# Transposing 23 token tiles with TensorE instead of with a transposing DMA

### What does this kernel compute?

```python
# L0_attn_x is (4, 8192, 1024), SHIFTS = (-32, -16, -4, -1, 1, 4, 16, 32)
def attn(x, gate_W, value_W, gamma, beta):
    v = jnp.einsum('bld,ed->ble', x, value_W)
    stacked = jnp.stack([v] + [jnp.roll(v, -s, axis=1) for s in SHIFTS], axis=2)
    gates = jax.nn.sigmoid(jnp.einsum('bld,ed->ble', x, gate_W)).reshape(B, L, 9, D)
    out = jnp.sum(stacked * gates, axis=2)
    return layernorm(out) * gamma + beta
x = x + layernorm(attn(layernorm(x), ...))
x = x + layernorm(ffn(layernorm(x), ...))   # quantised linear, depthwise conv of 3, silu, quantised linear
```

### What does the change do?

For the 23 later tiles the row-wise tile is loaded from `x1_dram` into a buffer of the `vr` ring, TensorE transposes it in eight 128x128 pieces ahead of a step of the joint between two groups, and ScalarE copies the result from PSUM to `x1T`, as for the first ten tiles. The first six tiles of a group are transposed before gate steps 2 to 7 of the last round of the group before, the other two before the first two value steps of their own group. The transposing loads and their semaphores go. The ring's order of users now holds both kinds.

```diff
+for _g in range(1, 4):
+    for _i, _k in enumerate(V_POS[_g]):
+        _s = G_STEP[_g - 1, NJ - 1, _i + 2] if _i < 6 else USTART[10 * _g] + _i - 6
+        TP_BEFORE.setdefault(_s, []).append(_k)
...
-VR_USER = [s for s in G_NUM if STEPS[s][2] or STEPS[s][4] not in IN_PLACE_TILES]
-VR_NUM = {s: m for m, s in enumerate(VR_USER)}
+VR_USER = []
+VR_NUM = {}
+for _s in range(NS):
+    for _k in TP_BEFORE.get(_s, ()):
+        if _k >= NSTART:
+            VR_NUM["t", _k] = len(VR_USER)
+            VR_USER.append(("t", _k))
+    if STEPS[_s][0] == "g" and (STEPS[_s][2] or STEPS[_s][4] not in IN_PLACE_TILES):
+        VR_NUM["g", _s] = len(VR_USER)
+        VR_USER.append(("g", _s))
...
+    def vr_free(m):
+
+        kind, at = VR_USER[m]
+        return (s_mm, tiles_done(at)) if kind == "t" else (s_prod, STEPS[at][6] + 1)
...
             def load_v(s):
-                if s in VR_NUM:
+                for k in TP_BEFORE.get(s, ()):
+                    if k >= NSTART:
+                        m = VR_NUM["t", k]
+                        E.wait_ge(*vr_free(m - 6))
+                        E.wait_ge(s_x1s, 16 * (k - NSTART + 1))
+                        E.dma_start(out=vr[:, m % 6, :], in_=x1_d[V_ORDER[k]]).then_inc(s_vld[m % 6], 16)
+                if ("g", s) in VR_NUM:
...
                     if m >= 6:
-                        E.wait_ge(s_prod, STEPS[VR_USER[m - 6]][6] + 1)
+                        E.wait_ge(*vr_free(m - 6))
...
-                for g in range(1, 4):
-                    for i, k in enumerate(V_POS[g]):
-                        if tick == G_STEP[g - 1, NJ - 1, i] + 2:
-                            E.wait_ge(s_mm, steps_done(G_STEP[g - 1, NJ - 1, i] + 1))
-                            E.wait_ge(s_x1s, 16 * (k - NSTART + 1))
-                            E.dma_start_transpose(out=x1T[:, x1_slot(k)], in_=x1_d[V_ORDER[k]]).then_inc(s_x1t[x1_slot(k)], 16)
...
-                    E.wait_ge(s_x1b, k + 1)
+                    if k < NSTART:
+                        E.wait_ge(s_x1b, k + 1)
+                        row = pr[:, k % 3, :]
+                    else:
+                        m = VR_NUM["t", k]
+                        E.wait_ge(s_vld[m % 6], vld_done(m))
+                        row = vr[:, m % 6, :]
                     tp = ps[:, bank(p), :].bitcast(BF16)
                     for kc in range(DC):
-                        mm = E.transpose(tp[:, 128 * kc:128 * kc + 128], pr[:, k % 3, 128 * kc:128 * kc + 128], identb[:])
+                        mm = E.transpose(tp[:, 128 * kc:128 * kc + 128], row[:, 128 * kc:128 * kc + 128], identb[:])
                     mm.then_inc(s_mm, 1)
...
                     k = STEPS[s][1]
-                    if k < NSTART:
-                        E.wait_ge(s_ev, tiles_done(k))
-                    else:
-                        E.wait_ge(s_x1t[x1_slot(k)], x1t_done(k))
+                    E.wait_ge(s_ev, tiles_done(k))
```

More of the change, by code:

```diff
@@ L303, in build_program @@
     s_hmv, s_hsu = (semaphore(n) for n in ("hmv", "hsu"))
-    s_val, s_xld, s_x1t, s_vst = semaphores("val", 4), semaphores("xld", NSTART), semaphores("x1t", 9), semaphores("vst", 10)
+    s_val, s_xld, s_vst = semaphores("val", 4), semaphores("xld", NSTART), semaphores("vst", 10)
     s_vld, s_gld, s_gst, s_gsw = semaphores("vld", 6), semaphores("gld", 2), semaphores("gst", 2), semaphores("gsw", 2)
@@ L356, in x1_slot @@
         return 8 if k == 0 else (k - 1) % 9
-    def x1t_done(k):
-        return 16 * len([r for r in range(NSTART, k + 1) if x1_slot(r) == x1_slot(k)])
+    def vr_free(m):
+        kind, at = VR_USER[m]
+        return (s_mm, tiles_done(at)) if kind == "t" else (s_prod, STEPS[at][6] + 1)
     def vld_done(m):
-        return 16 * sum(2 if STEPS[VR_USER[r]][4] == HALO else 1 for r in range(m % 6, m + 1, 6))
+        return 16 * sum(2 if VR_USER[r][0] == "g" and STEPS[VR_USER[r][1]][4] == HALO else 1 for r in range(m % 6, m + 1, 6))
     def w_chunk(c):
@@ L407, in load_v @@
             def load_v(s):
-                if s in VR_NUM:
+                for k in TP_BEFORE.get(s, ()):
[5 more added lines that the diff above has]
+                if ("g", s) in VR_NUM:
                     _, _, j, _, t, _, _ = STEPS[s]
-                    m = VR_NUM[s]
+                    m = VR_NUM["g", s]
                     if m >= 6:
-                        E.wait_ge(s_prod, STEPS[VR_USER[m - 6]][6] + 1)
+                        E.wait_ge(*vr_free(m - 6))
                     for k in range(stored[0] + 1, v_needed(t, j) + 1):
@@ L707, in _ @@
                     g3 = GR_NUM[tick] % 3
-                    if tick in VR_NUM:
-                        m = VR_NUM[tick]
+                    if ("g", tick) in VR_NUM:
+                        m = VR_NUM["g", tick]
                         E.wait_ge(s_vld[m % 6], vld_done(m))
```

### What does the profiler show before the change?

How to read it: one execution, slowest core, us unless ns; L and a number is a source line. 1 busy time by engine, 2 the same in 40 slices (tenths; PEclk the granted TensorE clock), 3 DMA queues, 4 the chain that set the end, 5 groups by cost and what they waited for, 6 DMA issues and landing times.

```text
span 2157.8 us, 34855 instructions; the slowest of 8 cores (2120.0 to 2157.8 us)
## 1 busy us (share of the span) xinstructions
PE 2047.9 (95%) x10466; PEld 996.9 (46%) x10466; DVE 1511.8 (70%) x2199; ACT 1153.7 (53%) x1599; POOL 514.1 (24%) x856
## 2 busy tenths in 40 slices
PE   5998998999998999999999979999999999999998
PEld 2443443444443444444444545454454544555553
DVE  3245653487753777637765897988979889788784
ACT  2222223676754688778983754555455554444430
POOL 2000000366512554015530001222212222001111
PEclk9999999999999999999999999999999999999999
DMA  9799999999999799999987221212242231211112
GB/s 210 194 234 214 249 244 191 342 322 327 315 263 288 252 313 310 308 329 299 313 302 211 75 103 45 65 49 89 69 79 65 62 88 50 60 50 40 40 46 82
DMA packets 170546, 387.78 MB, mean 180 GB/s; under 512 B 71702, under 2 KB 80230, under 8 KB 163704
## 3 DMA queue, kind: packets, MB, share of 16 engines
q1 hardware_dynamic: 135896, 278.55, 43.9%
q10 hardware_dynamic: 32592, 86.03, 10.9%
q0 software_dynamic: 1872, 20.97, 6.3%
HBM read 303.05 MB, written 88.64 MB: 182 GB/s over the span
## 4 chain that ended last, share of the span: by engine, by line
PE 75%; DVE 8%; DMA 7%; issue 5%; SPq 4%; ACT 1%; POOL 0%; DVEq 0%; ACTq 0%; POOLq 0%
PE ps L1146 39%; PE ps L1163 16%; PE ps L1201 15%; PE ps L1132 3%; SPq L446 3%; DMA vr<-v_dram 2%; DVE cv L757 2%; DMA gate_t<-gate_prep 1%; DMA x1T<-x_dram 1%; DVE cv L736 1%; DMA v_dram<-gr 1%; DVE hsb L885 1%; DMA gate_t<-gw_dram 1%; DVE hsa L885 1%; DMA gate_t<-value_prep 1%
## 5 line engine op out<-in xcount | busy, mean ns | idle before, releaser
L1146 PE MATMUL ps<-gate_t,x1T 128*128 128x512 bf16 x4608 | 1001.4, 380 | 16.6 <-DMA gate_t<-gate_prep 9.2
L1146 PEld LDWEIGHTS ps<-gate_t,x1T 128*128 128x128 bf16 x4608 | 451.2, 98 | 564.1 <-issue 25.8
L1163 PE MATMUL ps<-k3w,m_t 128*128 128x386 bf16 (+1 forms) x2816 | 499.1, 323 | 28.7 <-DVE cv L757 27.6
L953 ACT ACTIVATE gr<-ps 128x1024 bf16<-128x1024 f32 x288 | 291.3, 1017 | 342.2 <-PE ps L1146 292.5
L981 ACT ACTIVATE cv<-ps,cw_s 128x384 f32<-128x384 f32 (+1 forms) x352 | 200.8, 570 | 379.2 <-PE ps L1163 379.2
L1163 PEld LDWEIGHTS ps<-k3w,m_t 128*128 128x128 fp8e4 x2816 | 272.0, 98 | 249.0 <-issue 58.2
L731 DVE TENSOR_TENSOR pr<-gr,vr 128x1024 bf16<-128x1024 bf16 x256 | 176.5, 689 | 282.7 <-ACT gr L953 235.9
L736 DVE SCALAR_TENSOR_TENSOR cv<-ps,cw_s,cv 128x384 f32<-128x384 f32 (+1 forms) x352 | 210.8, 599 | 117.7 <-ACT cv L981 116.9
L751 DVE TENSOR_TENSOR acc<-acc,pr 128x1024 f32<-128x1024 f32 x224 | 272.7, 1218 | 0.0
L1201 PE MATMUL ps<-m_t,hsa 128*128 128x512 fp8e4 x896 | 216.3, 380 | 0.0
L757 DVE SCALAR_TENSOR_TENSOR cv<-ps,cw_s,cv 128x384 f32<-128x384 f32 (+1 forms) x352 | 209.8, 596 | 0.0
(11 more groups left out here) (121 smaller groups left out, 1841.7 us busy)
## 6 DMA issues: line engine op xcount, KB each, us to landing
vr<-v_dram SPq DMA_DIRECT2D x259, 256.0 KB, 9.1
wf<-w_prep SPq DMA_DIRECT2D x128, 512.0 KB, 10.8
gate_t<-gw_dram SPq DMA_DIRECT2D x27, 2048.0 KB, 12.0
gate_t<-gate_prep POOLq DMA_DIRECT2D x9, 2048.0 KB, 19.0
gw_dram<-gate_t ACTq DMA_DIRECT2D x9, 2048.0 KB, 15.8
xt<-x_tm SPq DMA_DIRECT2D x32, 512.0 KB, 9.8
x_dram<-acc ACTq DMA_DIRECT2D x32, 512.0 KB, 7.8
xt<-x_dram SPq DMA_DIRECT2D x32, 512.0 KB, 4.1
```

The source lines that it names most:

```text
L953: E.activation(gr[:, GR_NUM[s] % 3, :], ps[:, u:u + 2, :], AF.Sigmoid).then_inc(s_ev, 1)
L1146: mm = E.matmul(ps[:, u + h, :], x1T[:, t % 9, kc, :], gate_t[:, unit % 2, kc, 512 * h:512 * h + 512], start=(kc == 0), stop=(kc == DC - 1))
L1163: mm = E.matmul(ps[:, W1_BANK[f], 0:w], m1_t[:, hc, 128 * kc:128 * kc + 128], k3w[p % 2][:, kc, 0:w], start=(kc == 0), stop=(kc == DC - 1))
```

### What were the times without the change?

| what | us |
|---|---|
| time, median of 3 runs | 2265.85 |
| the three runs | 2150.91, 2265.85, 2321.8 |
| the profiled execution's own time | 2159.32 |
| its span (core 1, the slowest) | 2157.8 |
| spans of cores 0 to 7 | 2120.0, 2157.8, 2136.6, 2131.6, 2124.6, 2136.4, 2128.9, 2145.7 |
| TensorE busy in the span of core 1 | 2047.9 (95%) |
| VectorE, ScalarE busy | 1511.8 (70%), 1153.7 (53%) |

### What happened to the run time?

Run time went up by 0.84%.

The changed kernel is slower: 2163.76 us (median of 6 runs), 1.0084 times the kernel before, with a 95% interval of 1.0068 to 1.0101. A second set of runs beside another set of the kernel before gave 1.0082 (1.0057 to 1.0108). The compared runs of the kernel before average 2147.3 us beside the changed kernel, so the loss is 16.4 us by the times and 18 us by the ratio; the profiled execution of the kernel before took 2159.32 us, 12 us above that average.

The account below looks back on a forecast made before the run. TensorE was taken to bound the kernel at the joints between token groups. Removing 25.7 us and adding 10.4 us gave 15 us less, from 2159 to about 2144 us; the forecast was 2143 us, range 2115 to 2172 us.

Parts of the forecast that it names:

- The stops at the joints: Between token groups TensorE waits 9.97 and 3.33 us at the first joint, 8.19 us at the second, none at the third.
- Taking the transposing loads out: On TensorE's path at the joints: removes 9.97 + 3.33 + 8.19 us of waits and about 4 us at low clock, 25.7 us.
- The base of the forecast: Time of the slowest core before the change, 2159 us, from which 15 us were taken off.
- The transposes cost 10.4 us: Added to TensorE's path at the joints: 23 tiles of eight transposes at 0.45 us, 10.4 us.
- Copying the tiles out of PSUM: ScalarE evicts 23 tiles more, beside TensorE and not in its path; no time was added for it.
- The row loads land in 9.1 us and leave 9.7 us ahead: Around a joint, six shared buffers let loads leave about three steps ahead, 9.7 us against 9.1 us to landing.
- remote case: Row loads land in twice the time; TensorE waits about 2.8 us before 23 transposes, 65 us, about 2205 us; slower chance 0.05.
- A stop also costs time at the low clock: After each stop at the first two joints matmuls run slow for a while, 1.6 and 2.6 us more.

### Why was the prediction wrong?

The prediction said 15 us faster; the kernel became 16.4 us slower (18 us by the ratio, 1.0084). The main cause: the change puts two costs on TensorE's path, 10.4 us of transposes and 10.6 us of waits for the plain row loads (mean of the cores; 14.7 us in the slowest), and takes out less than both. With both costs cut down (the transposes moved four steps later, and only one of eight pieces transposed) the kernel took 2141.6 us against 2165.5 us for the changed kernel on the same chip, and was then faster than the kernel before, at 0.9969. The time lies within the 2115 to 2172 us that the prediction gave, but by the width of that range and not by its mechanism.

Point by point:

- *The stops at the joints come from transposing loads in SyncE's queue and would go.* Right. They went on all cores, the waits for gate weights from DRAM too, and a load now holds the queue for 0.32 us instead of up to 15.95 us. With the 23 tiles left untransposed altogether the time fell by 18 us (0.9915). That is about the most that a cheaper way of transposing could win here.
- *Taking the transposing loads out is worth 25.7 us.* Too much: 18 us of the time, 12.2 us as the mean of the cores. It was read from core 1, the slowest of one execution, which waited 18.2 us for the loads where the others waited 0.3 to 6.1 us; and that execution took 2159.32 us where the compared runs average 2147.3 us. The base of the forecast was thus 12 us high.
- *The transposes cost 10.4 us.* Right in size: a tile takes 0.44 to 0.45 us. Leaving out seven eighths of them, with the transposes placed late, brought 9.2 us by the ratios where 9.1 us were expected. Where a transpose waits for its load, more work hides: with each of the 23 tiles transposed twice the time rose by 5.5 us at most, by the ratio not at all, and the waits fell by 4.9 us.
- *Copying the tiles out of PSUM does not delay TensorE.* Nothing speaks against it: TensorE waits for none of these copies on any core.
- *The row loads land in 9.1 us and leave 9.7 us ahead, so they cost nothing unless all land in twice that time.* This is the step that failed: the wait was left out of the sum and kept as a remote case, by a median over all 259 loads of shifted values, and it measured 10.6 us. (The remote case itself is added up wrongly: 2144 us and 65 us are 2209 us, not 2205.) The typical row load was faster than 9.1 us, 5.5 us. But one load of each group leaves right behind a 2 MB load of value weights, lands just after it, in up to 14.4 us, and TensorE needs it 7.7 to 8.6 us after its issue. These late loads make most of the waits: 5.7 us, 1.8 us and 3.2 us at the three joints, as means. With the value weights issued from another queue, and so earlier, the waits of the second and third joint fell to 0.1 and 0.7 us; with the transposes four steps later they were gone there, and the time fell from 2163.76 to 2154.29 us (by the ratio more, from 1.0084 to 1.0012). At the first joint 3.8 to 5.2 us stayed in both: there the 2 MB themselves take longer, 12.5 to 15.0 us against 8.8 to 11.4 us at the later joints of the changed kernel; why was not taken apart.
- *A stop also costs time at the low clock.* Right, and now it stands on the other side of the sum. By the windows of core 6 after, the granted clock is 0.85 in the stretch with the wait of 6.57 us and 0.68 in the next six microseconds, means of stretches that hold both levels, 1.2 and 2.4 GHz, and full after that (columns: stretch, busy us and count of TensorE, its weight loads, VectorE, ScalarE and GpSimd, granted clock, DMA share, GB/s):

```profile
340.00:350.00 10.00, 3.37 (x18) 1.57 (x17) 4.87 (x7) 2.28 (x3) 0.00 (x0) 0.85 0.98 317
350.00:356.00 6.00, 6.00 (x37) 2.60 (x38) 0.00 (x0) 1.13 (x2) 0.00 (x0) 0.68 1.00 371
356.00:362.00 6.00, 5.95 (x64) 3.34 (x54) 4.73 (x9) 3.47 (x5) 0.29 (x2) 1.00 1.00 397
```

The gate step behind that wait took 5.30 us instead of 3.62 us, 1.7 us more; behind the 4.47 us of the third joint it took 4.57 us, and behind the waits of 2.35 and 1.27 us nothing was lost. The Trainium skill, in TensorE: Matmul & The Clock Gate, Part 1, says the same of an idle array: it falls to half rate and comes back with work; this trace agrees, with 0.68 in the stretch that holds the change.

The late load itself: the Trainium skill, in DMA: Bandwidth & Descriptors, section on queues, rings and completion order, says that each DMA engine takes the descriptors of one queue in their order and goes round between queues. The trace fits the first half, with up to 14.4 us for a 256 KB load behind 2 MB in its own queue against a median of 5.5 us. The going round did not help the small load here: with the 2 MB in a second queue, a row load issued 2.7 us behind them still landed 0.95 us after them (core 0, first joint), and the other cores show the same. Why is not shown.

### What carries over to other kernels?

Before a load is put on the path of the busiest engine, look at which large transfer is under way at that moment, in its own queue or in another: one 256 KB load behind 2 MB stopped TensorE where most of the others of its group landed unnoticed, and no median shows it. Read the waits of every core, not of the slowest in one execution: a stall that differs from core to core is worth its mean to most of them and its maximum to the metric. And price the whole exchange against a run with neither way: here 18 us were to be won, and the replacement cost 29 to 36 us.

### What did the runs show of the hardware?

- A transposing load of 256 KB held SyncE's queue for 1.2 to 16.06 us at issue over all cores (medians of a core 2.1 to 3.6 us), a plain one mostly for 0.32 us (1.14 at most on core 6).
- Eight transposes of 128x128 between full matmul steps ran in 0.45 us at the full granted clock.
- In the changed kernel and in the one with the value weights on GpSimd, the first 256 KB row load behind a 2 MB load, issued 0.6 to 5.8 us after it, landed 0.2 to 2.3 us after it on every core (first and third joint, where the traces tell both landings), whether the 2 MB were in the same queue or in GpSimd's. Issuing the 2 MB from GpSimd helped at the second and third joint, where they then left earlier, and only moved the wait to other tiles at the first.
